# Narrow masks, split P x V and threshold rows in a causal attention phase

## The edit

The mask product of 128 columns of the identity and 512 mask columns becomes four products, each of 32 columns of the identity and the 4 x 32 mask columns of its block on the diagonal. What the blocks of 32 outside of the diagonal need comes from seven rows that are added to both stacked operands (-1e38 and 0 in one, 0 and 1 in the other), filled once by DMA in each of the three buffers; the products contract over 103 and 106 rows instead of 96 and 99. P x V of a group is split in two pieces, each at a diagonal unit, and the masks of both passes are issued right behind it. P x V has two PSUM banks, the second of which is also the bank of the transposes. The second pass runs six units behind the first, and some copies and projections move by a unit.

```diff
-    ROWS = MROW + 3
+    NTHR = 7
+    SROW = MROW + NTHR
+    ROWS = SROW + 3
...
-            LEAD = 4
+            LEAD = 6
-            PV, SIDE = bank[6], bank[7]
+            PV, SIDE = bank[6:8], bank[7]
...
+                    def diagonal_mask(bank_of, mask):
+
+                        ps = bank_of[:, :].rearrange("p (h k) -> p h k", k=P)
+                        for t in range(P // BLK):
+                            rows = slice(t * BLK, (t + 1) * BLK)
+                            mm(ps[rows, :, rows], ident_bf[:, rows], mask[:, :, rows], stop=False, skip_group_check=True)
+
+                    def first_mask(b, u):
...
+                        if u >= 2 or b.after(1):
+                            pe.wait_ge(max_done, b.n * U + (u - 1))
+                        diagonal_mask(PS1[u % 2], mask_qk)
...
-                        if diagonal:
-                            mm(ps[:], ident_bf[:], mask_qk[:], stop=False, skip_group_check=True)
                         for j in range(G):
-                            last = mm(ps[:, j, :], q_stk[b.m][0:MROW, h0 + j, qb * P:(qb + 1) * P],
-                                      k_stk[b.m][0:MROW, h0 + j, kb * P:(kb + 1) * P],
+                            last = mm(ps[:, j, :], q_stk[b.m][0:SROW, h0 + j, qb * P:(qb + 1) * P],
+                                      k_stk[b.m][0:SROW, h0 + j, kb * P:(kb + 1) * P],
...
+                    def second_mask(b, u):
+
+                        if u >= 2 or b.after(1):
+                            pe.wait_ge(exp_done, b.n * U + (u - 1))
+                        diagonal_mask(PS2[u % 2], mask_kq)
...
+                    def values_first(b, g):
+
+                        pe.wait_ge(exp_done, b.n * U + (3 * g + 2))
...
+                        for j in range(G):
+                            h = G * g + j
+                            mm(ps[BLK * j:BLK * (j + 1), :], v_sb[b.m][:, 0, h, :], p0[:, h, :],
+                               stop=False, skip_group_check=True)
+
+                    def values_second(b, g):
+
+                        pe.wait_ge(exp_done, b.n * U + (3 * g + 3))
+                        ps = PV[g // 2][:, y_cols(g)]
+                        for j in range(G):
+                            h = G * g + j
+                            last = mm(ps[BLK * j:BLK * (j + 1), P:T], v_sb[b.m][:, 1, h, :], p1[:, h, :],
+                                      start=False, skip_group_check=True)
+                        last.then_inc(pv_ready, 1)
...
                         for u in range(U):
+                            second, has_second, v = ((old, has_old, u + U - LEAD) if u < LEAD else
+                                                     (now, has_now, u - LEAD))
+                            diagonal = unit(u)[3]
+                            if u in (0, 3, 6) and has_old:
+                                values_first(old, u // 3 + 1)
+                            if u in (2, 5, 8) and has_old:
+                                values_second(old, u // 3 + 1)
+                            if u == 9 and has_now:
+                                values_first(now, 0)
+                            if u == 11 and has_now:
+                                values_second(now, 0)
+                            if diagonal and has_nxt:
+                                first_mask(nxt, u)
+                            if diagonal and has_second:
+                                second_mask(second, v)
                             if has_nxt:
                                 first_scores(nxt, u)
```

More of the change, by code:

```diff
@@ L61, in mk_layer @@
     NPROD = 6
-    ROWS_SET = 13
     MROW = NPROD * D
-    ROWS = MROW + 3
+    NTHR = 7
+    SROW = MROW + NTHR
+    ROWS = SROW + 3
     SCALE = float(D) ** -0.5
@@ L70, in mk_layer @@
     Q_PARTS = (0, 1, 2, 0, 1, 0)
+    ROWS_SET = 6 + 2 + 6
     UNITS = ((0, 0), (1, 0), (1, 1))
@@ L106, in mk_layer @@
         rows_set = sem("rows_set")
-        ones_set = sem("ones_set")
+        thr_made, thr_set = sem("thr_made"), sem("thr_set")
         fold_ps = sem("fold_ps")
@@ L175, in mk_layer @@
             mask_kq = tile(pa, "mask_kq", [P, G, P], BF16)
-            ones_k = tile(pa, "ones_k", [3, T], BF16)
+            thr_q = tile(pa, "thr_q", [NTHR, T], BF16)
+            thr_k = tile(pa, "thr_k", [NTHR + 3, T], BF16)
             p0 = tile(pa, "p0", [P, H, T], F32)
@@ L275, in step @@
                             sp.wait_ge(nmT_saved, b.n + 1)
-                            sp.dma_start(q_stk[b.m][MROW:ROWS, :, :], nmT[:, :]).then_inc(nmax_loaded[b.m], 16)
+                            sp.dma_start(q_stk[b.m][SROW:ROWS, :, :], nmT[:, :]).then_inc(nmax_loaded[b.m], 16)
                         if live(i, s + 2):
@@ L314, in live @@
                         return i is not None or 0 <= c < NB
-                    def first_scores(b, u):
+                    def diagonal_mask(bank_of, mask):
[4 more added lines that the diff above has]
+                    def first_mask(b, u):
@@ L318, in first_scores @@
                         if u == 0 and b.known == 0:
                             pe.wait_ge(rows_set, ROWS_SET)
-                            pe.wait_ge(ones_set, 3 * 16)
-                        if u == 0:
-                            pe.wait_ge(stk_loaded[b.m], (b.round + 1) * (16 * 2 * NPROD))
                         if u >= 2 or b.after(1):
                             pe.wait_ge(max_done, b.n * U + (u - 1))
+                        diagonal_mask(PS1[u % 2], mask_qk)
+                    def first_scores(b, u):
+                        if u == 0:
+                            if b.known == 0:
+                                pe.wait_ge(thr_set, 6 * 16)
+                            pe.wait_ge(stk_loaded[b.m], (b.round + 1) * (16 * 2 * NPROD))
@@ L326, in first_scores @@
                         qb, kb, h0, diagonal = unit(u)
+                        if not diagonal:
+                            if u >= 2 or b.after(1):
+                                pe.wait_ge(max_done, b.n * U + (u - 1))
                         ps = PS1[u % 2][:, :].rearrange("p (h k) -> p h k", k=P)
-                        if diagonal:
-                            mm(ps[:], ident_bf[:], mask_qk[:], stop=False, skip_group_check=True)
                         for j in range(G):
-                            last = mm(ps[:, j, :], q_stk[b.m][0:MROW, h0 + j, qb * P:(qb + 1) * P],
-                                      k_stk[b.m][0:MROW, h0 + j, kb * P:(kb + 1) * P],
+                            last = mm(ps[:, j, :], q_stk[b.m][0:SROW, h0 + j, qb * P:(qb + 1) * P],
+                                      k_stk[b.m][0:SROW, h0 + j, kb * P:(kb + 1) * P],
@@ L339, in second_scores @@
                             pe.wait_ge(nmax_loaded[b.m], (b.round + 1) * 16)
-                        if u >= 2 or b.after(1):
-                            pe.wait_ge(exp_done, b.n * U + (u - 1))
                         qb, kb, h0, diagonal = unit(u)
+                        if not diagonal:
+                            if u >= 2 or b.after(1):
+                                pe.wait_ge(exp_done, b.n * U + (u - 1))
                         ps = PS2[u % 2][:, :].rearrange("p (h q) -> p h q", q=P)
-                        if diagonal:
-                            mm(ps[:], ident_bf[:], mask_kq[:], stop=False, skip_group_check=True)
                         for j in range(G):
@@ L405, in nmax_transposes, with y_cols @@
                         last.then_inc(nmT_ready, 1)
-                    def values(b, g):
-                        pe.wait_ge(exp_done, b.n * U + (3 * g + 3))
+                    def y_cols(g):
+                        return slice((g % 2) * T, (g % 2) * T + T)
+                    def values_first(b, g):
+                        pe.wait_ge(exp_done, b.n * U + (3 * g + 2))
                         if g == 0:
                             pe.wait_ge(v_saved, b.n + 1)
-                        if g % 2 == 0 and (b.after(1) or g == 2):
-                            pe.wait_ge(yT_saved, b.n * 2 + g // 2)
-                        cols = (g % 2) * T
+                            if b.after(1):
+                                pe.wait_ge(yT_saved, b.n * 2 - 1)
+                        if g == 2:
+                            if b.known is None or b.known + 1 < NB:
+                                pe.wait_ge(nmT_saved, b.n + 2)
+                            else:
+                                pe.wait_ge(yn_done, b.n * TB - 1)
+                        ps = PV[g // 2][:, y_cols(g)]
                         for j in range(G):
                             h = G * g + j
-                            mm(PV[BLK * j:BLK * (j + 1), cols:cols + T], v_sb[b.m][:, 0, h, :], p0[:, h, :],
+                            mm(ps[BLK * j:BLK * (j + 1), :], v_sb[b.m][:, 0, h, :], p0[:, h, :],
                                stop=False, skip_group_check=True)
+                    def values_second(b, g):
+                        pe.wait_ge(exp_done, b.n * U + (3 * g + 3))
```

(56 more changed lines are left out.)

## The program it belongs to

```python
# x: (16, 256, 256), 16 heads of 16; all in float32
c_kv = x @ Wdkv.T
q_lat = einsum('bhtd,hdl->bhtl', (x @ Wdq.T @ Wuq.T) per head, k_eff)
scores = einsum('bhtl,bsl->bhts', q_lat, c_kv) / sqrt(16)
scores = where(causal, scores, finfo.min)
y = softmax(scores) @ c_kv @ v_eff            # per head
x = layernorm(x + y)
x = layernorm(x + ffn(x))                     # 256 -> 1024 -> 256, weights quantised to MXFP4, gelu
```

## The kernel as it stood

| | before |
|---|---|
| measured, median of three | 470.05 us (466.49 to 470.09) |
| profiled execution's own time | 468.87 us |
| its span | 466.9 us |
| TensorE busy | 416.6 us (89%), 4149 products |
| TensorE weight loads | 323.2 us (69%) |
| VectorE busy | 357.3 us (77%) |
| ScalarE busy | 297.4 us (64%) |
| GpSimd busy | 160.5 us (34%) |
| granted TensorE clock | 0.96 |

### Its profile

The page is one execution under the profiler, slowest core; times in us unless marked ns, Lnnn a source line. Parts: engine busy times, 40 slices in busy tenths (PEclk is TensorE's granted clock), DMA queues, the critical chain, the costliest instruction groups (busy, mean ns, idle before and its releaser), DMA issues. The chain is left out here.

```text
span 466.9 us, 12179 instructions
## 1 busy us (share of the span) xinstructions
PE 416.6 (89%) x4149; PEld 323.2 (69%) x4149; DVE 357.3 (77%) x888; ACT 297.4 (64%) x535; POOL 160.5 (34%) x299
## 2 busy tenths in 40 slices
PE   2658899999999999999999989767999999999980
PEld 2436677777777777777777766436899888788870
DVE  1327888899889889888888988577566886786776
ACT  1313686787786677768768666645777667667650
POOL 4011332432433333233243341234006347347451
PEclk9957999999999999999999999996999999999995
DMA  6356544544554553454464351000000100110112
GB/s 192 124 157 192 140 118 137 155 135 106 153 153 118 159 137 112 138 148 118 123 165 128 83 148 26 4 2 0 2 0 1 45 18 32 45 45 0 45 46 91
DMA packets 46863, 43.64 MB, mean 93 GB/s; under 512 B 5201, under 2 KB 46569, under 8 KB 46825
## 3 DMA queue, kind: packets, MB, share of 16 engines
q1 hardware_dynamic: 46672, 43.08, 32.3%
q10 hardware_dynamic: 153, 0.07, 0.1%
HBM read 11.21 MB, written 4.19 MB: 33 GB/s over the span
## 5 line engine op out<-in xcount | busy, mean ns | idle before, releaser
L754 DVE TENSOR_REDUCE nmax<-bank 128x4 f32<-128x512 f32 x192 | 130.6, 687 | 36.2 <-PE bank L311 35.2
L545 ACT ACTIVATE p<-bank 128x512 f32<-128x512 f32 x192 | 112.9, 595 | 57.0 <-PE bank L311 53.9
L311 PE MATMUL bank<-k_stk,q_stk 96*128 96x128 bf16 x768 | 76.7, 223 | 1.2 <-DVE nmax L754 1.2
L311 PEld LDWEIGHTS bank<-k_stk,q_stk 96*128 96x128 bf16 x768 | 55.6, 99 | 29.1 <-issue 9.9
L311 PE MATMUL bank<-q_stk,k_stk 99*128 99x128 bf16 x768 | 73.9, 218 | 0.5 <-ACT p L545 0.5
L1076 ACT ACTIVATE h_f<-bank,up_bias 128x512 f32<-128x512 f32 x64 | 44.0, 688 | 38.6 <-PE bank L1039 37.4
L1187 DVE TENSOR_TENSOR h_lo<-h_f,h_hi 128x512 fp32r<-128x512 f32 x64 | 53.0, 836 | 20.2 <-ACT h_hi L1084 20.1
L311 PEld LDWEIGHTS bank<-q_stk,k_stk 99*128 99x128 bf16 x768 | 56.5, 97 | 16.1 <-ACT p L545 0.7
L1049 PE MATMUL bank<-w_q,h_hi 128*128 128x256 f32 x256 | 66.0, 292 | 1.1 <-DVE h_lo L1187 0.9
L1049 PE MATMUL bank<-w_q,h_lo 128*128 128x256 f32 x256 | 63.9, 280 | 0.0
L311 PE MATMUL bank<-mask_qk,ident_bf 128*128 128x512 bf16 x128 | 50.3, 393 | 8.3 <-DMA k_stk<-k_part 7.2
(11 more groups left out here) (142 smaller groups left out, 693.8 us busy)
## 6 DMA issues: line engine op xcount, KB each, us to landing
q_stk<-q_part SPq DMA_DIRECT2D x96, 128.0 KB, 2.4
k_stk<-k_part SPq DMA_DIRECT2D x96, 128.0 KB, 2.4
x_in<-in_L_attn_x_dram SPq DMA_DIRECT2D x16, 256.0 KB, 2.9
xr<-in_L_attn_x_dram SPq DMA_DIRECT2D x16, 256.0 KB, 2.9
out_dram<-y SPq DMA_DIRECT2D x8, 512.0 KB, 2.9
cc<-cc_low SPq DMA_DIRECT2D x32, 64.0 KB, 2.0
w_raw<-in_L_ffn_up_kernel_dram SPq DMA_DIRECT2D x1, 1024.0 KB, 7.9
w_raw<-n_L_ffn_down_kernel_dram SPq DMA_DIRECT2D x1, 1024.0 KB, 8.4
```

The source lines that it names most:

```text
L311: return nc.tensor.matmul(o, lhsT, rhs, start=start, stop=stop, **kw)
L545: nc.scalar.activation(dst, PS2[u % 2][:, :].rearrange("p (h q) -> p h q", h=G), ACT.Exp, scale=SCALE).then_inc(exp_done, 1)
L754: nc.vector.tensor_reduce(nmax[:, u % 3, h0:h0 + G], PS1[u % 2][:, :].rearrange("p (h k) -> p h k", h=G), axis=AX_X, op=ALU.max, negate=Tr ...
```

## Timing with the edit

New time over old: 1.0777, so slower.

| | before | changed |
|---|---|---|
| median | 470.07 us (466.49 to 470.13) | 506.08 us (499.33 to 515.71) |
| ratio, 95% interval | 1 | 1.0777 (1.0707 to 1.0848) |
| span of the profiled execution | 466.9 us | 504.1 us |

What follows compares the result with a forecast made beforehand. TensorE was taken to bound the attention phase: 1.7 us saved less 0.6 us is 1.1 us a batch, 17 us over sixteen; after VectorE's quarter and a 1 us tail some 12 us remain, giving 458 us, range 446 to 471 us.

Steps and rivals of the forecast that it cites:

- TensorE's work in the steady steps of the attention phase: TensorE in the attention phase: said to bound it, busy 59.29 of 60 us, about 16.4 us a batch.
- Sixteen narrow mask sets for sixteen wide masks: Masks of a batch: 3.6 us of wide masks replaced by 1.9 us of narrow sets, a gain of 1.7 us.
- four more changes of tile shape and back: P x V in eight pieces instead of four: perhaps 0.2 us per pair of shape changes, 0.6 us a batch.
- 1.1 us a step: Net saving of TensorE per batch of 16.4 us, 17 us over sixteen batches.
- The 16.4 us a batch of the prediction: Attention phase: ten batches in 165 us, taken as about 16.4 us each.
- the 0.12 us a set that was assumed: Narrow mask set on TensorE: taken between 0.06 us with overlapping strips and 0.20 us at 49 ns a product.
- The case named as the strongest against the forecast: Masks at 49 ns, shape changes over 0.2 us, two waits before first scores: 0.5 us more a batch, 478 us; slower 0.13.
- 1 us of tail: End of the attention phase: the second pass, two units further behind, adds about 1 us.
- ride along for nothing: Threshold rows in the score products: no added time, since these products last by their columns.
- give back a quarter: VectorE, then at 92%, gives perhaps a quarter of the gain back as waits for its maxima.
- 86% of busy time: VectorE in the attention phase, busy 51.69 of 60 us: binds only after TensorE has shed work.
- 49 ns each that P x V's records suggested as a floor: P x V on TensorE: sixteen records in 0.79 us; at that rate a mask set costs 0.20 us, nothing won.

## Afterwards

### Why the prediction was wrong

The prediction was 458 us and the measured time 506.08 us, 7.8% over the kernel before. It took the time from TensorE's work in the steady steps of the attention phase (a step is one batch further), and there it was right about what the change saves. What it left out made the loss: a step is no longer set by that work but by the late release of a buffer, TensorE's loop got stalls where it jumps back, and the phase starts 5 us later.

**TensorE's own work: right in kind.** Sixteen narrow mask sets for sixteen wide masks (a gain of 1.7 us), less the price of four more changes of tile shape and back (0.6 us), were to save 1.1 us a step. (Four at 0.2 us are 0.8, so by its own terms 0.9.) At full clock a step's work is 14.9 us, against about 16.6 us before: 1.7 us saved. (The 16.4 us a batch of the prediction came from a rounded count; a step was 16.8 us.) A narrow set costs 0.06 us from start to start where a wide mask costs 0.23, so the four strips do overlap; with the 0.17 us that the second of two sets takes ahead of the scores, a pair costs 0.23 us, just the 0.12 us a set that was assumed. The pieces cost next to nothing: the two of a group take 0.24 and 0.46 us up to the masks behind them, the whole took 0.79. The threshold rows cost TensorE nothing in a step, since the score products still start 0.23 us apart in groups of four. The case named as the strongest against the forecast, narrow masks at 49 ns a product and dear changes of shape, did not happen. The Trainium skill, TensorEngine Tiling (Array Packing), Key Properties under Tiling Modes, says that different tiles can run at the same time and that changing the mode drains the engine. The trace agrees with the first (0.06 us a set); for the second, a mask set ahead of the return to the scores takes 0.17 us instead of 0.06, so the change of mode costs about 0.1 us.

**The failed step: the longer lead was priced as 1 us of tail.** The second pass was seen only as work that ends two units (twelfths of a step) later. It is also what lets go of the three buffers of stacked operands. Twelve loads for the batch after next wait for the last second-pass unit of the oldest batch. With a lead of six that is unit 5 of a step. With the loop written out, where the clock is full, the chain reads: 6.6 us from the step's start to that release, 8.6 us in which one queue issues twelve loads, 1.9 us to land, 17.1 us together; the measured step is 17.04 us, of which TensorE waits 2.15. Before, the first load went out 4.3 us into the step (127.35 to 131.69 us); the same issues and landing behind it end at 14.8 us, inside a step of 16.8. The lead alone, put into the kernel before with its wide masks, cost 26 us (495.23 us, ratio 1.0562).

**Left out: a program that grew inside a loop.** TensorE's nine middle steps are three passes of a loop over three steps. Each of the two jumps back now costs 4.0 to 4.3 us in which the profile shows no releaser. With only this loop written out the changed kernel took 481.44 us, 25 us less; the kernel before, written out in the same way, took 466.07 us, 2 us less (ratio 0.9953). The stall belongs to the narrow masks in the body and not to the lead: with a lead of six and wide masks no such stall is there, with a lead of three and narrow masks it is (11.0 us). The Trainium skill, Runtime: NRT & Kernel Launch, Instruction fetch mechanics, says that a taken branch whose target isn't in the instruction window forces a fetch by DMA before execution can go on. The trace agrees as far as it goes: the stalls stand at the head of the loop's body and vanish with the jump. In the kernel before, the loop needed fewer packets of instructions than the same steps written out (22 against 31), in the changed kernel more (43 against 37), as if its body were fetched again in each pass. That the body outgrew the window is still an inference; no run varied its size.

**Left out: the filling of the threshold rows.** The prediction let them ride along for nothing. ScalarE issues six loads to fill them where three filled a smaller block before, and does so ahead of its first copy of q, which comes at 24.62 us instead of 20.70. The first score products start at 36.30 us instead of 31.43. All the kernels with narrow masks have it: they start their scores at 34.2 to 37.7 us, those with wide masks at 29.5 to 31.4. No run took the fill away alone.

**The main cause, in numbers.** The largest part of the loss, some 25 us, was gone when TensorE's loop was written out; the late release of the operand buffers comes next, with 9 us in the steps, then the late start with 4. Between the two profiled executions lie 37.2 us: 3.9 up to the first transposes of the maxima, 32.8 from there to the last, 0.5 behind them. Written out, both kernels, the middle part differs by 9.3 us (257.0 against 247.8): that is the late release with the half clock that goes with it, net of the work saved. The rest of the middle part, some 25 us, came and went with TensorE's loop, which is worth 2 us or less in the kernel before.

Of these 25 us, 11 lie in the four steps around the two jumps (155.09 to 195.91 and 215.77 to 257.67 us, 7.1 and 4.1 us longer than the same steps written out). In the kernel with a lead of three the four steps around the jumps took 39.2 and 40.1 us a pair, where others took 33.1: 13 us. The other 14 us lie in steps without a jump, more of them at half clock, and 5.8 of these before the first jump was taken, in instructions that are the same in both programs. So they are not shown to be the jump's. The windows of 60 us between 60 and 300 us bound the clock's part: at granted clocks of 0.94, 0.92, 0.87 and 0.90 the changed kernel lost at most 22 us to half clock (60 x 0.37), written out at most 10 (60 x 0.17); TensorE's waits and stalls there came to 36.8 us against 29.0. The waits for the operands also grew to 3.3 to 3.7 us in the steps with half clock, where the chain of issues was longer (203.90 to 214.03 us, 10.1 us, ahead of the step that starts at 215.77); no run tells why. Two things weaken the 25 us: the changed kernel was not run again beside the written-out one, and with the operand loads on ScalarE's queue the written-out loop together with later transposes took 489.51 us, where the loop kept had taken 484.0.

**Why the saved 1.7 us a step would not have come in anyway.** The prediction let VectorE give back a quarter. It gives back two thirds or more. Three runs took the waits for the operands away. With a lead of three, a step took 16.5 to 16.9 us at full clock and TensorE waited up to 1.9 us for the split maxima. With four of the twelve loads left out and the loop written out, the same wait stood in 14 steps: 475.39 us. With the transposes of the maxima one unit later too, it turned into a wait of 1.1 to 1.7 us for the maxima: 469.94 us, ratio 0.997 (0.9929 to 1.0012), which can't be told from the kernel before, and is no better than that kernel written out (466.07 us). There a step took 16.3 us, 0.5 less than before, with VectorE busy 15.05 us of it (30.10 / 2); the late start took that back. The prediction took 86% of busy time as room for 14%. But with two banks between the engines, VectorE can't get ahead while it works off its last 2.6 us of a step (111.06 to 113.70 us in that run's timeline, 0.57 of it a wait for GpSimd), and the rest of its step is dense already.

What stays open: why one wait of 2 us is followed by half clock and the next isn't (in the written-out run the clock stays full behind six such waits, from 81.00 to 165.25 us, and falls at the seventh), and with it where 14 of the 25 us come from; and what the changed kernel would do with all loads in place and no late release, since both attempts to move loads to ScalarE's queue slowed ScalarE, and GpSimd's queue was not measured.

### What to carry to other kernels

Before a consumer is moved back by some units, list every buffer that it is the last reader of, and follow the chain from that release through all issues on its queue to the next use; it has to fit into the new, shorter step. Look at what a new constant costs once, at the start, and on whose queue it is issued. Count the instructions that a change adds inside a loop, and try the kernel with the loop written out before blaming the instructions. And an engine at 86% behind two buffers isn't spare: look at its densest stretch, since a step that loses 1.7 us on the first engine may lose 0.5 us in all.

### What the runs showed of the hardware

- Four products of 128 rows by 32 columns with 128 moving columns, on four strips, take 0.06 us together when the next has the same shape, 15 ns each, less than the 49 ns each that P x V's records suggested as a floor.
- A taken jump back cost TensorE 4.0 and 4.3 us once its loop body had grown; the same jump, in the loop without the narrow masks, left no idle time of its own in the profile.
- The granted clock fell to its lower level (1.2 GHz, half of 2.4) in the changed kernel around the head of many steps, for example 1.00 at 194 to 196 us, when TensorE stood still, and 0.50 at 198 to 200 us, when it was busy:

```profile
194.00:196.00 2.00, 0.09 (x2) 0.10 (x3) 0.93 (x6) 0.83 (x2) 0.72 (x1) 1.00 0.45 113
...
198.00:200.00 2.00, 2.00 (x26) 1.75 (x23) 1.23 (x4) 1.48 (x3) 0.00 (x0) 0.50 0.27 88
...
202.00:204.00 2.00, 2.00 (x37) 1.76 (x35) 2.00 (x5) 2.00 (x5) 0.90 (x1) 1.00 0.00 0
```

- One load of 128 KB takes 0.6 to 0.9 us to issue from SyncE, so twelve take 8.6 us, more than half of a step. Each lands 2.4 to 2.5 us after its issue (median), so the transfers themselves overlap.
